# Mixing x's second group as two fp32r parts, with q's projection moved between x's first tiles

### Which function is being tuned?

```python
q_emb = relu(cond @ W3 + b3)
v_sum = sum(x, axis=1, keepdims=True)
c = relu(((n * x + v_sum) * q_emb[:, None, :]) @ W2 + b2)     # x: 128 x 32 x 256, n = 32
# w1q, w3q, w2q: weights rounded to -s, 0 or s, where s = mean(abs(w))
h1 = einsum('bsd,hd->bsh', c, w1q)                            # w1, w3: 682 x 256
h3 = einsum('bsd,hd->bsh', c, w3q)
out = x + einsum('bsh,dh->bsd', silu(h1) * h3, w2q)           # w2: 256 x 682
```

### What does the change do?

- TensorE projects q and transposes the biases after the first of the two tiles of half 0, not after both.
- Halves 2 and 3 of x (the second group) are split into `x_hi`, rounded to fp32r by ScalarE, and `x_lo`, the rest, by VectorE. `mix` gets a fp32r copy, and TensorE adds two fp32r products in the place of one fp32 product. The parts lie in buffers that `g_hi` and `g_lo` use later.
- TensorE's order is now: half 0, two filler products, mix half 1, project half 0, mix half 2, project half 1, sum, project half 2, mix half 3.
- GpSimd, not VectorE, rounds `c_hi` of halves 0 and 1.
- W2 is loaded ahead of half 2, and SyncE's two semaphore increments come after these loads.

```diff
...
         g_hi = [sb(f"g_hi{j}", [P, GT], F32R) for j in range(HC)]
         g_lo = [sb(f"g_lo{j}", [P, GT], F32R) for j in range(HC)]
         g_rest = sb("g_rest", [P, GT], F32R)
+
+        x_hi, x_lo = [[part[h][:].rearrange("p (t d) -> p t d", t=HTT) for h in range(HALVES)] for part in (g_hi, g_lo)]
 
         bank = ctx.enter_context(nc.psum_tensor("bank", [P, 8, BANK], F32))
 
...
 
         @block.sync
         def _(sp):
-            for free in o_free:
-                sp.sem_inc(free, 1)
             def load_half(n):
                 g, h = n // HALVES, n % HALVES
                 sp.dma_start(kept(g)[:, h * HTT:(h + 1) * HTT], x_v[g, :, h * HTT:(h + 1) * HTT]).then_inc(got_half[n - 1], 16)
...
             for t in range(HTT):
                 sp.dma_start(kept(0)[:, t], x_v[0, :, t]).then_inc(got_first[t], 16)
             load_half(1)
+            sp.dma_start(W2_sb[:], W2.rearrange("(c p) n -> p c n", p=P)).then_inc(got_W2, 16)
             load_half(2)
-            sp.dma_start(W2_sb[:], W2.rearrange("(c p) n -> p c n", p=P)).then_inc(got_W2, 16)
+            for free in o_free:
+                sp.sem_inc(free, 1)
 
             sp.wait_ge(zeroed, 2)
             load_w13(w1_sb, w1, got_w1)
...
                                         ALU.subtract).then_inc(c_lo_done, 1)
 
             for n in range(EARLY):
-                pool.wait_ge(early_hi_done, n + 1)
+                if n < HALVES:
+
+                    pool.wait_ge(relu_done, DC * (n + 1))
+                    nc.gpsimd.tensor_copy(half_of(c_hi, n), ct[:, n % NCT]).then_inc(first_hi_done, 1)
+                    pool.wait_ge(first_hi_done, n + 1)
+                else:
+                    pool.wait_ge(early_hi_done, n - HALVES + 1)
                 nc.gpsimd.tensor_tensor(half_of(c_lo, n), ct[:, n % NCT], half_of(c_hi, n).bitcast(F32),
                                         ALU.subtract).then_inc(early_lo_done, 1)
             def add_x(g):
...
                                          w2_ps[1][0:HR, (HC - W2_HALF) * D:(STEPS - W2_HALF) * D], ACT.Sign
                                          ).then_inc(T2_copied, 1)
 
+            def hi_of_x(h):
+                act.wait_ge(got_half[HALVES - 1 + h], 16)
+                for t in range(HTT):
+                    nc.scalar.copy(x_hi[h][:, t], kept(1)[:, h * HTT + t]).then_inc(x_hi_done, 1)
+
+            hi_of_x(0)
             relu(0)
             abs_sum(0, w1_sb, 1, got_w1[1], 32)
+            hi_of_x(1)
             relu(1)
             abs_sum(1, w3_sb, 0, got_w3[0], 16)
             abs_sum(1, w3_sb, 1, got_w3[1], 32)
...
         def _(pe):
             def mix_x(n):
 
-                if n:
-                    pe.wait_ge(got_half[n - 1], 16)
+                g, h = n // HALVES, n % HALVES
+                if n == 1:
+                    pe.wait_ge(got_half[0], 16)
+                if g:
+                    pe.wait_ge(mix_rounded, 1)
                 if n == 3:
 
                     pe.wait_ge(x1_done, 2)
...
                     pe.wait_ge(b_cols_done, 1)
                 mixed = mixed_of(n)
                 for t in range(HTT):
+                    if n == 0 and t == 1:
+                        project_q()
+                        transpose_b()
                     if n == 0:
                         pe.wait_ge(got_first[t], 16)
+                    if g:
+                        pe.wait_ge(x_lo_done, h * HTT + t + 1)
                     for c in range(DC):
-                        col = c * HT + t * P
-                        last = pe.matmul(mixed[:, col:col + P],
-                                         kept(n // HALVES)[:, n % HALVES * HTT + t, c * P:(c + 1) * P], mix[:],
-                                         start=True, stop=True)
+                        there = mixed[:, c * HT + t * P:c * HT + (t + 1) * P]
+                        cols = slice(c * P, (c + 1) * P)
+                        if g == 0:
+                            last = pe.matmul(there, kept(0)[:, h * HTT + t, cols], mix[:], start=True, stop=True)
+                        else:
+
+                            pe.matmul(there, x_hi[h][:, t, cols], mix_r[:], start=True, stop=False)
+                            last = pe.matmul(there, x_lo[h][:, t, cols], mix_r[:], start=False, stop=True)
                 last.then_inc(mixed_done, 1)
+
+            def project_q():
+                pe.wait_ge(got_W3, 16)
+                pe.wait_ge(condT_copied, 1)
+                for c in range(DC):
+                    pe.matmul(qT_ps[:, c, :], W3_sb[:, c * P:(c + 1) * P], condT[:], start=True, stop=True
+                              ).then_inc(q_done, 1)
+
+            def transpose_b():
+                pe.wait_ge(got_b, 16 * 2)
+                pe.transpose(b_cols_ps, b_rows[:], ident[0:2 * DC, 0:2 * DC]).then_inc(b_cols_done, 1)
 
             def project_c(n):
                 pe.wait_ge(x1_done, n + 1)
...
             pe.wait_ge(const_ready, 2)
             pe.wait_ge(got_cond, 16)
             pe.transpose(condT_ps, cond_sb[:], ident[:]).then_inc(condT_done, 1)
-            for _ in range(2):
-                pe.matmul(bank[:, 7, 0:P], blank[:], blank[:], start=True, stop=True)
+            def keep_busy(n):
+                for _ in range(n):
+                    pe.matmul(bank[:, 7, 0:P], blank[:], blank[:], start=True, stop=True)
+
+            keep_busy(2)
             pe.wait_ge(mix_ready, 6)
             mix_x(0)
-            pe.wait_ge(got_b, 16 * 2)
-            pe.transpose(b_cols_ps, b_rows[:], ident[0:2 * DC, 0:2 * DC]).then_inc(b_cols_done, 1)
-            pe.wait_ge(got_W3, 16)
-            pe.wait_ge(condT_copied, 1)
-            for c in range(DC):
-                pe.matmul(qT_ps[:, c, :], W3_sb[:, c * P:(c + 1) * P], condT[:], start=True, stop=True
-                          ).then_inc(q_done, 1)
+            keep_busy(2)
             mix_x(1)
-            mix_x(2)
             pe.wait_ge(got_W2, 16)
             project_c(0)
+            mix_x(2)
             project_c(1)
-            mix_x(3)
             pe.wait_ge(const_ready, 4)
             sum_partitions(0)
             project_c(2)
+            mix_x(3)
 
             pe.wait_ge(x1_done, EARLY - 1)
             transpose_w13(0, 0, w1_t)
...
                 dve.wait_ge(relu_done, DC * (n + 1))
                 nc.vector.tensor_copy(half_of(c_hi, n), ct[:, n % NCT]).then_inc(early_hi_done, 1)
 
+            def lo_of_x(h):
+                for t in range(HTT):
+                    dve.wait_ge(x_hi_done, h * HTT + t + 1)
+                    nc.vector.tensor_tensor(x_lo[h][:, t], kept(1)[:, h * HTT + t], x_hi[h][:, t].bitcast(F32), ALU.subtract
+                                            ).then_inc(x_lo_done, 1)
+
             def flat_weight(w):
                 return w[:].rearrange("p a b -> p (a b)")
 
...
             dve.wait_ge(mix_ready, 5)
             nc.vector.scalar_tensor_tensor(out=mix[:], in0=ident[:], scalar=float(S), in1=mix[:], op0=ALU.mult,
                                            op1=ALU.add).then_inc(mix_ready, 1)
+            dve.wait_ge(mix_ready, 6)
+            nc.vector.tensor_copy(mix_r[:], mix[:]).then_inc(mix_rounded, 1)
             dve.wait_ge(b_cols_done, 1)
             nc.vector.tensor_copy(b_cols[:], b_cols_ps).then_inc(b_cols_copied, 1)
             dve.wait_ge(q_ready, DC)
             parts = [slice(part[0] * D, (part[-1] + 1) * D) for part in PARTS]
             scale_mixed(0)
             scale_mixed(1)
+            lo_of_x(0)
             abs_sum(0, w1_sb, LOADED * D, got_w1[0])
             scale_mixed(2)
-            early_hi(0)
+            lo_of_x(1)
             limit(0)
             above_limit(0, w1_sb, w1_t, parts[0])
             scale_mixed(3)
-            early_hi(1)
             limit(1)
             above_limit(1, w3_sb, w3_t, parts[0])
             check_scales(slice(0, 1), 0)
```

More of the change, by code:

```diff
@@ L97, in adaln_ternary_ffn_kernel @@
         mix = sb("mix", [P, P], F32)
+        mix_r = sb("mix_r", [P, P], F32R)
         blank = sb("blank", [P, P], BF16)
@@ L167, in adaln_ternary_ffn_kernel @@
         checked_done = sem("checked_done")
-        early_hi_done, early_lo_done = sem("early_hi_done"), sem("early_lo_done")
+        first_hi_done, early_hi_done, early_lo_done = sem("first_hi_done"), sem("early_hi_done"), sem("early_lo_done")
         wT_done = sem("wT_done")
@@ L171, in adaln_ternary_ffn_kernel @@
         T1_copied, T3_copied, T2_copied = sem("T1_copied"), sem("T3_copied"), sem("T2_copied")
+        x_hi_done, x_lo_done, mix_rounded = sem("x_hi_done"), sem("x_lo_done"), sem("mix_rounded")
         mixed_done, xT_done, vsum_done, y_done, x1_done = sem("mixed_done"), sem("xT_done"), sem("vsum_done"), sem("y_done"), sem("x1_done")
```

### What did one profiled run look like?

How to read it: one execution, slowest core, us unless ns; L and a number is a source line. 1 busy time by engine, 2 the same in 40 slices (tenths; PEclk the granted TensorE clock), 3 DMA queues, 4 the chain that set the end, 5 groups by cost and what they waited for, 6 DMA issues and landing times.

```text
span 164.5 us, 2291 instructions
## 1 busy us (share of the span) xinstructions
PE 160.6 (98%) x765; PEld 132.5 (81%) x765; DVE 116.1 (71%) x186; ACT 88.9 (54%) x163; POOL 55.2 (34%) x52
## 2 busy tenths in 40 slices
PE   7999999999999999999999999999999999999992
PEld 3988777888887888788887888788887888788892
DVE  2166999988978891888548891888647880666863
ACT  3148788525744566355744566255744567255540
POOL 5014033321361266204841266203841267001600
PEclk9999999999999999999999999999999999999999
DMA  5998656666566597000160006000160006100063
GB/s 155 298 357 158 103 81 96 97 98 100 90 98 96 91 234 130 11 4 0 23 104 0 0 4 112 17 0 0 22 108 4 2 0 108 19 0 4 15 112 128
DMA packets 67412, 12.67 MB, mean 77 GB/s; under 512 B 63216, under 2 KB 67144, under 8 KB 67400
## 3 DMA queue, kind: packets, MB, share of 16 engines
q1 hardware_dynamic: 67104, 12.33, 38.1%
q10 hardware_dynamic: 296, 0.20, 0.5%
HBM read 8.32 MB, written 4.19 MB: 76 GB/s over the span
## 4 chain that ended last, share of the span: by engine, by line
PE 98%; DVE 0%; issue 0%
PE bank L516 49%; PE bank L559 21%; PE bank L444 17%; PE bank L543 3%; PE bank L429 3%; PE bank L478 1%; PE bank L459 1%; PE bank L491 1%; PE bank L471 0%; PE bank L453 0%; DVE xo L746 0%; PE bank L481 0%; PE bank L483 0%; PE bank L487 0%; DVE blank L688 0%
## 5 line engine op out<-in xcount | busy, mean ns | idle before, releaser
L516 PE MATMUL bank<-c_hi,T 128*128 128x512 f32 (+1 forms) x176 | 69.2, 393 | 0.0
L516 PE MATMUL bank<-c_lo,T 128*128 128x512 f32 (+1 forms) x176 | 68.8, 391 | 0.0
L380 ACT ACTIVATE silu<-bank,checked 128x512 f32<-128x512 f32 (+1 forms) x48 | 33.1, 689 | 51.5 <-PE bank L516 51.3
L731 DVE SCALAR_TENSOR_TENSOR gf<-bank,out_scale,silu 128x512 f32<-128x512 f32 (+1 forms) x42 | 31.3, 744 | 34.4 <-PE bank L516 30.8
L516 PEld LDWEIGHTS bank<-c_hi,T 128*128 128x128 f32 (+1 forms) x176 | 32.7, 186 | 7.6 <-issue 0.2
L516 PEld LDWEIGHTS bank<-c_lo,T 128*128 128x128 f32 (+1 forms) x176 | 32.8, 186 | 7.3
L268 POOL TENSOR_TENSOR x<-y,qT 128x512 f32<-128x512 f32 x12 | 13.7, 1144 | 53.3 <-DVE y L649 53.3
L444 PE MATMUL bank<-x,W_sb 128*128 128x256 f32 x128 | 29.3, 380 | 0.0
L559 PE MATMUL bank<-g_hi,T 128*128 128x512 f32 x70 | 28.5, 407 | 0.0
L739 DVE TENSOR_TENSOR g_lo<-gf,g_hi 128x512 fp32r<-128x512 f32 x40 | 28.4, 711 | 0.0
L387 ACT CAST g_hi<-gf 128x512 fp32r<-128x512 f32 x40 | 24.5, 612 | 5.4 <-DVE gf L731 5.1
(11 more groups left out here) (71 smaller groups left out, 113.9 us busy)
## 6 DMA issues: line engine op xcount, KB each, us to landing
xb<-in_x_dram SPq DMA_DIRECT2D x64, 64.0 KB, 2.5
out_dram<-turned SPq DMA_DIRECT2D x28, 128.0 KB, 2.7
xo<-in_x_dram SPq DMA_DIRECT2D x3, 256.0 KB, 4.3
w_sb<-in_L_ffn_w_dram SPq DMA_DIRECT2D x2, 384.0 KB, 5.9
w_sb<-in_L_ffn_w_dram SPq DMA_DIRECT2D x1, 682.0 KB, 7.7
w_sb<-in_L_ffn_w_dram SPq DMA_DIRECT2D x2, 256.0 KB
xo<-in_x_dram SPq DMA_DIRECT2D x1, 512.0 KB, 3.9
xo<-in_x_dram SPq DMA_DIRECT2D x2, 128.0 KB, 2.6
```

The costliest lines, as they stand in the source:

```text
L380: nc.scalar.activation(silu[r, m % 2, :], h1[j % 2][r], ACT.Silu, scale=checked[r, 0:1]).then_inc(silu_done, 1)
L516: last = pe.matmul(dst[j % 2][0:w, :], T13[:, k, col:col + w], part[:, g % NC, k, :], start=(i == 0), stop=(i == len(passes) - 1))
L731: nc.vector.scalar_tensor_tensor(out=gf[r, m % 3, :], in0=second, scalar=out_scale[r], in1=silu[r, m % 2, :], op0=ALU.mult, op1=ALU.mult). ...
```

### How fast was the old version?

| | before |
|---|---|
| time, median of 3 (lowest to highest) | 166.16 us (166.08 to 166.53) |
| the profiled execution: its time | 166.31 us |
| its span | 164.5 us |
| TensorE busy | 160.6 us (98%) |
| VectorE busy | 116.1 us (71%) |
| ScalarE busy | 88.9 us (54%) |
| GpSimd busy | 55.2 us (34%) |

### What happened to the run time?

The edit cost 0.73% of the run time.

The changed kernel takes 167.19 us (median of 22 runs, 166.35 to 168.77) against 166.15 us (22 runs, 165.56 to 168.29). The ratio is 1.0073, with a 95% interval of 1.0053 to 1.0094: slower by about 1 us. Of the 22 runs 6 took over 168 us with the changed kernel, the profiled one among them, and 2 with the kernel before; the medians of the others are 166.88 and 166.13 us.

What follows compares the result with a forecast made beforehand. The prediction took TensorE to bound the kernel where the change acts. From 166.16 us it took 0.8 for the split and added 0.2 for fillers, giving 165.56; it forecast 165.5 us, range 164.8 to 167.6 us.

Steps and rivals of the forecast that it cites:

- A fp32r product of 128 columns takes 0.06 to 0.07 us, so the split saves 0.8 us: Mixing two halves of x on TensorE: eight fp32r products take 0.5 us a half, saving about 0.8 us over both.
- A product already waits 0.27 us for VectorE, and the new subtractions can take back a few tenths: VectorE gains five operations and loses two; its new subtractions can take back a few tenths of a us.
- q's move shifts work without removing it: q's four instructions (1.02 us) leave the place between first and second half; in either order no work is removed.
- The fillers add 0.2 us: Two filler products added to TensorE's work, about 0.2 us.
- The way to the other side: Narrow fp32r products cost 0.22 us, each half 0.9 us more, ending near 168.0 us; slower by over 0.3%: chance 0.33.

### Why was the prediction wrong?

The forecast was 165.5 us, faster, by 0.8 us of TensorE's work removed and 0.2 us of fillers added. The kernel became 1.0 us slower, 167.19 us. Of the 1.7 us between forecast and result 0.8 us is a saving that was never there, and about 0.5 us a wait that the forecast did not have. That wait is also the main cause of the loss against the kernel before, and it comes from the new place of half 3 in TensorE's order: it is mixed right ahead of the transposes and sums that lead to its own projection, so VectorE's scaling of it (0.69 us) is no longer hidden, and TensorE stands still about 0.5 us. With the second group mixed in fp32 again the kernel still took 167.09 us; with half 3 also put back ahead of the first sum and of half 2's projection it took 166.48 us. Moving that one line in the kernel before took it from 166.13 to 167.22 us, with the same wait of 0.5 us and two others that the changed kernel does not have.

- *A fp32r product of 128 columns takes 0.06 to 0.07 us, so the split saves 0.8 us.* This step failed. It carried the spacing at 256 columns (0.12 us) down in proportion. Measured were 0.11 us at 128 columns and 0.11 us at 64. Eight of them are 0.89 us, and a fp32 half takes 0.92 us; so the 0.8 us were never there, and with the second group in fp32 again the time was as long (167.09 us). What the floor is was not isolated: every product has a weight load of 128 columns of its own, and the loads are spaced 0.11 us too. In the Trainium skill, "TensorE: Matmul & The Clock Gate", section "LDWEIGHTS (loading the stationary operand)", a load takes its columns divided by 1.2, in ns, an estimate of 107 ns for 128; the trace's 111 ns is close, and by that rule the eight products take 0.86 us.
- *A product already waits 0.27 us for VectorE, and the new subtractions can take back a few tenths.* This step failed too. What waited 0.27 us was a weight load; the products behind it lost 0.04 us at most (1.85 us from the last early projection to its transposes, against 1.81 to 1.83 us in the traces without that wait). A wait for VectorE did come, but through the order and not through the subtractions: with these left out, the wait was as long. The prediction looked at what VectorE gains and loses, and not at what stands between half 3's mixing and its projection: from 12.91 to 15.28 us it was a sum, the whole projection of half 2, four transposes and a sum before, and after the change only the four transposes and a sum, 0.4 us in all. The split invites that order: in one execution of the changed kernel VectorE finishes the remainders of half 3 at 12.61 us, while the projection that used to come just before half 3 ends at 11.54 us. That is argued from the trace; the split with half 3 early was not run.
- *q's move shifts work without removing it.* For the move alone no run shows it, as it lies in the stretch where the pace changes from one execution to the next. What can be read is the stretch behind it: from the first projection to c's products the kernel with half 3 early needs 9.69 us, and the kernel before 9.72 us for the same work (17.33 less 8.54, and half of the 1.85 us of two mixed halves, one of which stood earlier). The step passed over a wait, though: with half 2 moved behind the first projection, only half 1 covers VectorE's scaling of half 0. Where the fast pace comes early, TensorE stands still for about 0.2 us there: in the kernel with half 3 early half 1's products start at 6.41 us and take 0.9 us, the scaling ends at 7.40 us, and the projection starts at 7.55 us.
- *The fillers add 0.2 us.* They take 0.21 us where the slow pace still holds and 0.11 us where it has ended. Leaving them out gave 167.17 us, no difference that can be told; in the one trace of that run TensorE waited 0.34 us for W2 instead.
- *The way to the other side.* The prediction had a narrow fp32r product costing 0.22 us, and 168.0 us, where its own terms add up to 168.2 us. The price was half of that, and the loss came from elsewhere. That the time lies between the forecast and this is no merit of either sum.

What stays open is the other 0.35 us, which the kernel with q's move, the new order of loads, the fillers and GpSimd's rounding still takes over before (166.48 against 166.13 us). By the two stretches above it lies ahead of the first projection. The fillers can be 0.1 to 0.2 us of it and the wait behind half 1 about 0.2 us; whether the scaling or the load of W2 ends that wait was not tested, as in the three traces that show it the scaling ends at 6.9 to 7.5 us and W2 lands at 7.0 to 7.2 us. Besides, TensorE's first transpose starts at 3.29 to 3.51 us in all six traced executions with the new loads, and at 3.09 us in both with the old: the DMA for cond lands 2.4 to 2.6 us after its issue, against 2.1 to 2.2 us. That the order of loads does this was not tested alone, and these parts together are more than 0.35 us, so how it divides stays open.

### What carries over to other kernels?

Before fp32 products are split into fp32r parts, read the spacing of fp32r products at the very width that they will have: here one of 128 columns (0.11 us) was hardly cheaper than one of 256 (0.12 us), and the two parts cost as much as the one product that they replaced. When work moves in the program of the engine that bounds the kernel, look at what is left between it and its first user, since that is what hid the other engine's step. And where the first microseconds run at a pace that changes from one execution to the next, compare stretches behind them, or many runs, never one profile with one other.

### What did the runs show of the hardware?

- TensorE's slow pace at the start ends at very different times, in the same program: in one execution of the changed kernel eight instructions of 128 columns from 7.26 us on take 1.81 us, in another from 5.95 us on about 0.95 us, though TensorE had worked without a long gap from 0.98 us on in both. The profiled times were 168.48 and 166.35 us. In the Trainium skill, "TensorE: Matmul & The Clock Gate", section "What's actually happening", the array is throttled by default and activity releases it; the doubling of the pace agrees with that. The granted clock does not: it reads 1.00, the 2.4 GHz level, in all stretches read from 3.5 to 17.3 us of both executions, so no run here shows that the clock is the reason.
- The first fp32r product after fp32 ones can be followed by the next after 0.25 us and not 0.11 us (10.93 to 11.18 in the changed kernel; 0.13 us in one execution without the fillers), yet the stretch is no longer for it: projection and mixed half together take 2.66 us (13.88 to 16.54), and with fp32 mixing 2.71 us (12.16 to 14.87).
- VectorE's comparison of 128x512 takes 0.75 us alone, and 1.35 us (kernel before) and 1.74 us (kernel before with half 3 late) when it starts while GpSimd subtracts tiles of 128x512. In the changed kernel one runs beside GpSimd's rounding, starts ahead of its subtraction and takes 1.02 us, and the subtraction takes 1.60 us and not 1.27 us: there GpSimd bears part of the delay.
